# Gates of a recurrence mirrored by VectorE, its addend as a number, and filler products counted in halves

## What was changed

The update adds the number 1.0 instead of a tile's column, and the tile of signs and what was made from it is gone. The gates' tanh into the first half gets scale -1. In the 364 steps k > 0 where the work behind step k - 1 holds none of the pieces listed as busy for VectorE, ScalarE leaves out the second tanh, and VectorE writes the second half as -1 times the first; in the other 148 steps both are taken as before. Fillers are counted in halves (256 columns), five halves at most to begin with, and the formula assumes 1080 or 1135 ns for a step instead of 1190.

```diff
-            own(v.tensor_scalar(early.rnn_wh[:, 0:2, :], early.rnn_wh[:, 0:2, :], self.half_v[:], None, ALU.mult))
+            own(v.tensor_scalar(early.rnn_wh[:, 0:2, :], early.rnn_wh[:, 0:2, :], 0.5, None, ALU.mult))
...
+STEP_NS, MIRRORED_NS = 1135, 1080
+BUSY_VECTOR = ("mix", "bit_square", "bit_down1", "bit_norm", "project_z", "conv0", "conv1", "conv2", "conv3", "silu", "sums",
+               "decay1", "inside1", "inside3", "out", "end_add")
+
+def mirrored():
+    return [k > 0 and not any(step[2] in BUSY_VECTOR for step in steps_behind(k - 1)) for k in range(SEQ)]
+
+MIRRORED = mirrored()
+BENT = [sum(2 if m else 3 for m in MIRRORED[:k]) for k in range(SEQ + 1)]
...
-        n = min([KEEPERS.get(step[2], 3) for step in steps] + [3])
+        n = min([2 * KEEPERS.get(step[2], 3) for step in steps] + [5])
         tail = sum(TAIL_CYCLES.get(step[2], 0) for step in steps)
         own = 550 + sum(TAIL_NS.get(step[2], 0) for step in steps)
+        pace = MIRRORED_NS if k + 1 < SEQ and MIRRORED[k + 1] else STEP_NS
         while True:
-            ns = max(1190, own + 216 * n)
-            if k < 2 or sum(cycles[-2:]) + tail + n * BANK >= LEAST_SHARE * 2.4 * (sum(took[-2:]) + ns):
+            ns = max(pace, own + 108 * n)
+            if k < 2 or sum(cycles[-2:]) + tail + n * BANK // 2 >= LEAST_SHARE * 2.4 * (sum(took[-2:]) + ns):
                 break
             n += 1
...
-                    keep_clock(KEEPERS_BEHIND[k])
+                    keep_clock(KEEPERS_BEHIND[k] // 2)
+                    if KEEPERS_BEHIND[k] % 2:
+                        pe.matmul(idle_ps[:, 0:BANK // 2], core.ident_bf[:], core.busy[:, 0:BANK // 2], start=True, stop=True)
...
-                    for hf in range(2):
-                        a.activation(act[hf * RNN_H:(hf + 1) * RNN_H, k % 2, 1:2], gates[:, k:k + 1], ACT.Tanh).then_inc(bent_s, 1)
+                    a.activation(act[0:RNN_H, k % 2, 1:2], gates[:, k:k + 1], ACT.Tanh, scale=-1.0).then_inc(bent_s, 1)
+                    if not MIRRORED[k]:
+                        a.activation(act[RNN_H:P, k % 2, 1:2], gates[:, k:k + 1], ACT.Tanh).then_inc(bent_s, 1)
...
-                    v.wait_ge(bent_s, 3 * (k + 1))
-                    v.scalar_tensor_tensor(out=history[:, k + 1:k + 2], in0=act[:, k % 2, 1:2], scalar=w.sign[:], in1=act[:, k % 2, 0:1], op0=ALU.add, op1=ALU.mult).then_inc(stepped, 1)
+                    if MIRRORED[k]:
+                        v.wait_ge(bent_s, BENT[k + 1] - 1)
+                        v.tensor_scalar(act[RNN_H:P, k % 2, 1:2], act[0:RNN_H, k % 2, 1:2], -1.0, None, ALU.mult).then_inc(mirrored, 1)
+                        v.wait_ge(mirrored, sum(MIRRORED[:k + 1]))
+                    v.wait_ge(bent_s, BENT[k + 1])
+                    v.scalar_tensor_tensor(out=history[:, k + 1:k + 2], in0=act[:, k % 2, 1:2], scalar=1.0, in1=act[:, k % 2, 0:1], op0=ALU.add, op1=ALU.mult).then_inc(stepped, 1)
```

More of the change, by code:

```diff
@@ L1604, in __init__ @@
         self.rnn_bias = sb("rnn_out_bias", [P, D])
-        self.sign = sb("sign", [P, 1])
         self.loaded = nc.alloc_semaphore(name="tail_loaded")
@@ L1618, in load @@
         sp.dma_start(self.rnn_bias[:], d["L2_attn_out_b"].rearrange("(a n) -> a n", a=1).broadcast_to([P, D])).then_inc(self.loaded, 16)
-        sp.dma_start(self.sign[:], d["sign"]).then_inc(self.loaded, 16)
-    LOADS = 10
+    LOADS = 9
 class TailWork:
@@ L1635, in __init__ @@
         self.fv = s.sb("fv", [BIT_R, P])
-        self.half = s.sb("half", [P, 1])
-        self.half_v = s.sb("half_v", [P, 1])
         self.ternary, self.chain_s, self.exped = s.sem("ternary"), s.sem("ve_chain"), s.sem("exped")
@@ L1690, in scale_all @@
         own.mark(g.tensor_scalar(w.cols[:, :, 1:21], w.cols[:, :, 1:21], 0.5, None, ALU.mult))
-        own(g.tensor_scalar(self.half[:], w.sign[:], 0.5, None, ALU.mult))
-        own.mark(g.tensor_scalar(w.rnn_out[:], w.rnn_out[:], self.half[:], None, ALU.mult))
+        own.mark(g.tensor_scalar(w.rnn_out[:], w.rnn_out[:], 0.5, None, ALU.mult))
         g.wait_ge(self.exped, 1)
@@ L1735, in add_low @@
         v.wait_ge(early.rnn_in, 48)
-        own(v.tensor_scalar(self.half_v[:], w.sign[:], 0.5, None, ALU.mult))
         for x in (early.rnn_wx, early.rnn_wh, early.rnn_b):
@@ L1800, in keepers_behind @@
         counts.append(n)
-        cycles.append(tail + n * BANK)
+        cycles.append(tail + n * BANK // 2)
         took.append(ns)
@@ L1866, in scan_and_tail @@
         gate_summed, summed, bent_s, stepped = s.sem("gate_summed"), s.sem("summed"), s.sem("bent"), s.sem("stepped")
-        primed = s.sem("primed")
+        primed, mirrored = s.sem("primed"), s.sem("mirrored")
         names = ("mixed", "mix_stats", "mix_rstd", "mix_normed", "bit_turned", "bit_kept", "bit_made", "bit_relued",
@@ L2773 @@
     arrays["rnn_out"] = _np.concatenate([i["L2_attn_out_w"].T] * 2)
-    arrays["sign"] = _np.concatenate([-_np.ones((64, 1), f), _np.ones((64, 1), f)])
     arrays["bit_fastT"] = i["L2_ffn_fast_b"].T
```

## The computation

```python
def step(h, xt):
    cat = jnp.concatenate([xt, h], axis=-1)
    ff1 = jnp.tanh(cat @ ff1_w.T + ff1_b)
    ff2 = jnp.tanh(cat @ ff2_w.T + ff2_b)
    t_i = jax.nn.sigmoid((cat @ ta_w.T + ta_b) * TIME_DELTA + (cat @ tb_w.T + tb_b))
    h_new = ff1 * (1.0 - t_i) + t_i * ff2
    return (h_new, h_new)
```

## The kernel as it stood

| | before |
|---|---|
| time, median of 3 runs | 1254.21 us (1213.40 to 1265.28) |
| the profiled execution: its time, its span | 1213.93 us, 1212.1 us |
| spans of the 8 cores | 1206.4 to 1212.1 us |
| busy: TensorE, VectorE, ScalarE | 1069.8, 527.6, 540.5 us |
| fillers of the recurrence (L1908) | 1454, 402.2 us |
| tanh of the gates (L2106) | 1024, 163 ns each |
| update of the state (L2323) | 512, 220 ns each |

### Profiler output for the unedited kernel

One profiled execution on the slowest core, in us unless ns is written; L12 is line 12 of the kernel. 1 busy time (PEld: TensorE's weight loads), 2 busy tenths in 40 slices (PEclk: granted clock), 3 DMA queues, 4 the chain that ended last, 5 costly groups with the idle time before them and its releaser, 6 DMA issues. The chain is left out here.

```text
span 1212.1 us, 18697 instructions; the slowest of 8 cores (1206.4 to 1212.1 us)
## 1 busy us (share of the span) xinstructions
PE 1069.8 (88%) x6394; PEld 600.0 (50%) x6394; DVE 527.6 (44%) x1739; ACT 540.5 (45%) x2253; POOL 232.1 (19%) x705
## 2 busy tenths in 40 slices
PE   2668759979877999999999999999999999998764
PEld 1234522222233455555666665666666666655543
DVE  2654558558547211112444343444434334435444
ACT  1335124715722244444655554555545555533321
POOL 2121251112114000000121111222212122214240
PEclk9889889979987899999999999999999999999986
DMA  6830330020000100000000000000000000000000
GB/s 138 174 92 2 87 84 11 2 70 3 2 1 1 52 1 1 1 1 1 2 1 2 1 1 1 1 2 1 2 1 2 1 1 1 2 1 1 1 1 8
DMA packets 20335, 22.88 MB, mean 19 GB/s; under 512 B 4677, under 2 KB 15800, under 8 KB 19784
## 3 DMA queue, kind: packets, MB, share of 16 engines
q1 hardware_dynamic: 19920, 21.51, 7.0%
q10 hardware_dynamic: 312, 0.10, 0.0%
HBM read 16.50 MB, written 1.70 MB: 15 GB/s over the span
## 5 line engine op out<-in xcount | busy, mean ns | idle before, releaser
L1908 PE MATMUL ps<-busy,ident_bf 128*128 128x512 bf16 x1454 | 402.2, 378 | 0.0
L2106 ACT ACTIVATE rnn_act<-ps 64x1 f32<-64x1 f32 x1024 | 167.3, 163 | 288.4 <-PE ps L2013 272.1
L2323 DVE SCALAR_TENSOR_TENSOR rnn_history<-rnn_act,tail_sign 128x1 f32<-128x1 f32 x512 | 112.5, 220 | 421.2 <-ACT rnn_act L2108 421.1
L2013 PEld LDWEIGHTS ps<-rnn_history,early_rnn_wh 128*64 128x64 f32 x1024 | 97.8, 134 | 202.8 <-DVE rnn_history L2323 175.1
L2014 PE MATMUL ps<-rnn_history,early_rnn_wh 128*128 128x1 f32 x1024 | 195.9, 261 | 0.0
L1908 PEld LDWEIGHTS ps<-busy,ident_bf 128*128 128x128 bf16 x1454 | 151.9, 120 | 61.2
L2014 PEld LDWEIGHTS ps<-rnn_history,early_rnn_wh 128*128 128x128 f32 x1024 | 152.3, 188 | 7.6
L2013 PE MATMUL ps<-rnn_history,early_rnn_wh 128*64 128x1 f32 x1024 | 141.4, 207 | 0.9 <-DVE rnn_history L2323 0.9
L2108 ACT ACTIVATE rnn_act<-ps 128x1 f32<-128x1 f32 x512 | 87.6, 171 | 12.3
L593 PE MATMUL ps<-l_KS,l_QS 128*128 128x512 bf16 (+1 forms) x192 | 71.1, 376 | 11.8 <-DMA l_QS<-l0a_mparts 7.9
L584 PE MATMUL ps<-busy,ident_bf 128*128 128x512 bf16 x96 | 39.2, 464 | 20.5 <-PEq L162 15.4
(11 more groups left out here) (504 smaller groups left out, 1456.7 us busy)
## 6 DMA issues: line engine op xcount, KB each, us to landing
tail_w_in<-in_L_attn_W_in SPq DMA_DIRECT2D x1, 1552.0 KB, 10.5
l_QS<-l_parts SPq DMA_DIRECT2D x6, 256.0 KB, 5.2
l_KS<-l_parts SPq DMA_DIRECT2D x6, 256.0 KB, 5.8
w_routed<-in_moe_wT SPq DMA_DIRECT2D x1, 1024.0 KB, 14.1
early_moe_up<-in_moe_gate_upT SPq DMA_DIRECT2D x1, 1024.0 KB, 5.3
l_ex_w_in<-in_L_ffn_w_in SPq DMA_DIRECT2D x1, 768.0 KB, 8.1
l_ex_w_out<-in_moe_w_outT SPq DMA_DIRECT2D x1, 768.0 KB, 12.4
l_QS<-scratch_qk SPq DMA_DIRECT2D x3, 256.0 KB, 4.1
```

Source lines behind the costliest of these rows:

```text
L1908: pe.matmul(idle_ps, core.ident_bf[:], core.busy[:], start=True, stop=True)
L2013: pe.matmul(gates[:, k:k + 1], wh[:, 1, 0:RNN_H], history[:, k:k + 1], start=False, stop=True, skip_group_check=True).then_inc(gate_summed, 1)
L2106: a.activation(act[hf * RNN_H:(hf + 1) * RNN_H, k % 2, 1:2], gates[:, k:k + 1], ACT.Tanh).then_inc(bent_s, 1)
L2323: v.scalar_tensor_tensor(out=history[:, k + 1:k + 2], in0=act[:, k % 2, 1:2], scalar=w.sign[:], in1=act[:, k % 2, 0:1], op0=ALU.add, op1=A ...
```

## On the chip

Slower: a run takes 5.9% more time than it did.

The changed kernel takes 1292.08 us (median of 4 runs, 1284.95 to 1298.77), 1.0589 times the time before (95% interval 1.0408 to 1.0771): slower. The ratio leaves out runs of either kernel in which one die took longer than the other at a lower clock.

A forecast was written before the change was run, and what follows sets the result against it. The 512-step recurrence was taken as the bound: a three-engine chain in bare steps, TensorE in most tile steps. Savings of 14.5 and 15.5 us, together 30, gave 1213.4 - 30 = 1183 us, range 1163 to 1207.

The forecast's parts named there:

- The clock stays at 1.00: Whole 512-step recurrence: TensorE's granted clock, 1.00 before, does not fall; kernel ends at 1183 us.
- a fall of the clock: Bare steps and parts of tile steps: five halves let TensorE's clock halve; kernel near 1250 us; chance of slower 0.06.
- A step without tile work is a chain through three engines: 128 recurrence steps without tile work: gates' product, tanhs, VectorE's update; each 0.113 us shorter, 14.5 us together.
- 0.053 by adding a number: VectorE's state update on every step's chain: 220 ns with a tile addend, 167 ns with a number, 0.053 us less.
- 0.06 by the mirror: Steps without tile work: leaving out ScalarE's second tanh of the gates starts the last tanh 0.06 us earlier, not 0.17.
- The steps with tile work give 0.04 us each: 384 recurrence steps, with tile work or lighter ones between: fewer fillers on TensorE save 0.04 us each, 15.5 us.
- The total without a fall: Whole kernel: both kinds of steps together save 30 us, 1213.4 to 1183 us.

## Looking back

### Why the prediction was wrong

**The main cause.** The kernel became slower (1292.08 us, 1.0589 times the time before) because TensorE's granted clock fell from 1.00 to 0.50 at step 148 of 512 on every core and stayed there for some 13 to 230 us, in which a step takes 2.44 instead of about 1.33 us. Two things had to meet: a hole of 1 us, in which TensorE waits for a tanh behind a table load of 1.28 us on ScalarE, and thinner fillers around it. The hole alone is in the kernel before, whose clock holds. With the table loaded ahead of the recurrence and the fillers left thin, the clock held and the kernel took 1199.8 us, 0.984 of the time before; on core 0 the recurrence then took 646.2 us from the first to the last update, and 748.1 us with the fall. With the hole left and seven half fillers added in the steps around it, the clock held too and the kernel took 1203.3 us. With the thin fillers put on the kernel before and nothing else changed, the clock fell on every core and the kernel took 1304 to 1413 us. So the fall is not the mirror's doing. How the thin fillers act stays open: they leave fewer columns around the hole, and they also make it longer (0.95 us before, 0.99 in the changed kernel, 0.89 with the seven halves), and no run separates the two.

By the Trainium skill, page "TensorE: Matmul & The Clock Gate", section "What's actually happening", the default state of the clock is the throttled one and activity releases it. The traces show the two levels, 0.50 and 1.00. They also show the clock at 0.50 for up to 230 us while the profile counts PE as busy throughout; why the cores come back at such different times is not settled by any run here.

**Step by step.**

- *The clock stays at 1.00.* The prediction of 1183 us took this as the likeliest case; a fall of the clock was its way to a slower kernel, with a chance of 0.06 and a time of 1250 us. This is the step that failed: the clock fell to 0.50 on all eight cores, and the kernel took 1292 us. The prediction named the right quantity, fewer filler columns, but expected the fall first in the steps without tile work, where the clock stayed 1.00, and named no place in the tile steps. The table load and the hole could be seen in the trace of the kernel before (a PE wait of 0.95 us); the prediction looked at mean paces and a quiet step and did not look for the place where TensorE already idles.
- *A step without tile work is a chain through three engines, and loses 0.113 us: 0.053 by adding a number and 0.06 by the mirror.* It lost about 0.07 us (1.185 to 1.115). Two parts were wrong. The old step was set by TensorE's own queue: with mirror and number but the old fillers it stayed at 1.185 us and the kernel at 0.9999 of the time before; with the old chain and fewer fillers it was 1.165 us. And what the mirror gave was taken back: the last tanh came 0.07 us earlier, close to the 0.06 forecast, but the update started 0.10 us after it instead of 0.04. In the built program the first of the update's two waits rode on the update itself, and the wait for the last tanh became an instruction of its own before it. With the table ahead and the two waits swapped, the gap was 0.03 us, the step 1.08 us and the kernel 1189.1 us. With the table ahead and no mirror the kernel took 1194.6 us, no more than the 1199.8 us with it (ratios to before 0.979 to 0.9856 and 0.9808 to 0.9876).
- *The addend as a number makes the update 0.053 us shorter.* Right: 220 to 160 ns.
- *The steps with tile work give 0.04 us each, 15.5 us.* At full clock they gave about 0.027. With the table ahead the recurrence lost 666.4 - 646.2 = 20.2 us on core 0; about 9 of it are 128 steps without tile work at 0.07 us, and 1 is the hole, which leaves some 10 us for 384 steps. The step that was mis-sized is what a filler less gives in time.
- *The total without a fall.* At 0.984 of the time before, the change would have stayed within 2%: about 19 us less than 1213 and not 30.

### What to carry to other kernels

Before products that only keep TensorE's clock are thinned, look in the trace for the longest PE wait: in this kernel the few steps around one wait of 1 us decided, and the mean said nothing of them. Take the wait away first; here one word ahead of a loop moved a table load out of it. When a shorter chain brings nothing, check whether the engine that it feeds is still at its own queue. Where an instruction waits for two events, try both orders of the waits: here, with the wait for the later event written first, the update started 0.03 instead of 0.10 us after that event.

### What the runs showed of the hardware

- Seven half fillers in a dozen steps around the hole decided over some 89 us (1292.1 against 1203.3 us). After a fall the clock stayed at 0.50 for up to 230 us while PE counted as busy throughout, so the loss is far larger than the hole.
- The table load took 1.28 us, the Exp started 0.02 us behind it, and the load 0.02 us behind the tanh before. The Trainium skill, page "ScalarE: Activation LUTs", section "What ACT_TABLE_LOAD costs", gives about 1283 ns for the load and about 1380 ns more for a drain; the trace agrees with the first and shows no second part here, and the measurement decides.
- VectorE's update started 0.10 us after the last tanh where the wait for that tanh was an instruction of its own ahead of it, and 0.03 us after it where the waits were swapped; the steps without tile work took 1.11 and 1.08 us.
- The same update on 128x1 took 220 ns with its addend read from a tile and 160 ns with the number 1.0.
